# Attention and feed-forward layer on eight cores: the first x tiles and the values' and keys' weights in one DMA queue, the first values in column halves

## Chip, cores and metric

The kernel runs on all eight cores of one Trainium2 chip, each with its own share of the work and no exchange between them. The metric is the device time of the slowest core in microseconds (us), smaller being better.

## The reference

One transformer layer on x of shape (4, 2048, 2048), float32. First attention with grouped keys and values (32 query heads, 8 key and value heads of 64):

```
h = layernorm(x)
q = h @ Wq + bq;  k = h @ Wk + bk;  v = h @ Wv + bv
x = x + softmax(q k^T / 8) v @ Wo + bo
```

Then a gated feed-forward part on layernorm(x) with integer weights that are turned to floats by (w - 128) * scale: x = x + (silu(h Wg^T) * (h Wu^T)) Wd^T. Only the opening of the attention part is touched by the change: layernorm, the transposes, the values and the keys.

## The kernel before, in words

Each core has one batch and 1024 of its queries, but needs keys and values of all 2048 tokens. It reads x as 16 tiles of 128 tokens by 2048 columns, float32, 1 MB each, in the order given by ORDER (the core's tiles 8 to 15 first, then 0 to 7); below, tile g or x g is the g-th in that order. Program text is emitted once, in Python, into one list of instructions for each engine; each engine works through its list in order, and all waits are written out by hand on semaphores.

A tile passes these helpers. `ld_x` (L286) issues the load of x into one of four slots (`XT`), waiting until the tile four before it has been normalised. `stats1` (L313) takes the mean and variance on VectorE and calls `rstd` (L298), two small ScalarE activations. `norm1` (L322) writes normalised bf16 on VectorE and so frees the x slot. `tr1` (L326) transposes the 128 by 2048 tile in 16 TensorE transposes into PS_D, and `trev` (L345) has ScalarE copy both halves to SBUF (`HT`). `vproj` (L351) multiplies one tile by the values' weights WV in 16 matmuls of 512 columns (tile 0: in two column halves of 256, each behind its own half of WV), into alternating halves of PS_A. `vev` (L371) adds the bias on VectorE, writing the values. `kproj` (L381) multiplies one quarter of the keys' weights, WK(m), by four tiles at a time into PS_B, `kev` (L394) evicts on ScalarE.

SyncE's queue (hardware-generated) has all loads of x. GpSimd's queue (software-generated) has the loads that cast float32 to bf16: WV in two halves of 2 MB read and 1 MB written (L276), then a memset of ones in the values' array (L278), then WK in four pieces of 1 MB read and 0.5 MB written (L432). Before x2, SyncE waits for the first half of WV; before WK, GpSimd waits for x3.

The order of the work is written out from L427. After the opening (tile 0 up to its values) comes a loop over g of 16 rounds (L443): transposes of tile g+1, values of tile g, eviction of g-1, normalisation of g+2, statistics of g+3, load of g+6, and from g = 4 on one key product kproj(g-4). At g = 12 the first four pieces of the query weights are requested on GpSimd. After the loop come the last key products and the first query tiles (`q_first`, L468), then attention and the feed-forward part.

Of the kernel before, what the change touches and what calls it, by code (L numbers as in the profile page):

```python
# [16 lines left out]
P = 128  # L17
# [7 lines left out]
KB = 1024  # L25
# [16 lines left out]
def build_program():  # L42
    nc = bass.Bass("TRN2", target_bir_lowering=False)

    xt = nc.dram_tensor("xt", [S, D], F32, kind="ExternalInput")
# [20 lines left out]
    with ExitStack() as ctx:  # L66
# [10 lines left out]
        def bfv(off, cols):  # L77
            return vb[:, off // 2: off // 2 + cols]
# [22 lines left out]
        for _s in (["XDC", "XDI", "BOB", "WV0", "WV1"]  # L101
                   + ["WK%d" % i for i in range(4)]
                   + ["XD%d" % i for i in range(4)]
                   + ["WQ%d" % i for i in range(4)]
                   + ["WO%d" % i for i in range(4)]
                   + ["XC%d" % i for i in range(4)]
                   + ["X2C%d" % i for i in range(4)]
                   + ["XR%d" % i for i in range(5)]
                   + ["X2O%d" % i for i in range(5)]
                   + ["RW0", "RW1", "RW2", "RW3", "HSP", "HRL0", "HRL1", "HRL2",  # L110
                      "DS0", "DS1", "DWC0", "DWC1", "PE", "ACT", "DVE", "GP"]
                   + ["RG%d" % i for i in range(13)]
                   + ["XL%d" % i for i in range(2)]
                   + ["P%s%d" % (k, i) for k in "VTC" for i in range(4)]
                   + ["O%s%d" % (k, i) for k in "XYZ" for i in range(4)]
                   + ["OT%d" % i for i in range(4)]
                   + ["OV%d" % i for i in range(4)]):
            SEM[_s] = ctx.enter_context(nc.semaphore(_s))

        PE = SEM["PE"]  # L120
        ACT = SEM["ACT"]
# [7 lines left out]
        def y_dma(sname, out, in_):  # L129
            s = SEM[sname]  # L130
            EL["y"].append(lambda e, o=out, i=in_:
                           e.dma_start(o, i).then_inc(s, 16))
            DC[sname] += 16
            return DC[sname]

        def g_dma(sname, out, in_):
            s = SEM[sname]
            EL["g"].append(lambda e, o=out, i=in_:
                           e.dma_start(o, i).then_inc(s, 16))
            DC[sname] += 16  # L140
            return DC[sname]
# [7 lines left out]
        def t_wait(sem, val):  # L149
            _wait(EL["t"], sem, val)  # L150
# [7 lines left out]
        def y_wait(sem, val):  # L158
            _wait(EL["y"], sem, val)

        def g_wait(sem, val):
            _wait(EL["g"], sem, val)

        def mm(out, l, r, start, stop, inc=False, skip=False):
            if inc:
                C['pe'] += 1
                EL["t"].append(lambda e, o=out, ll=l, rr=r, a=start, b=stop, k=skip:
                               e.matmul(o, ll, rr, start=a, stop=b,  # L168
                                        skip_group_check=k).then_inc(PE, 1))
            else:  # L170
                EL["t"].append(lambda e, o=out, ll=l, rr=r, a=start, b=stop, k=skip:
                               e.matmul(o, ll, rr, start=a, stop=b,  # L172
                                        skip_group_check=k))
            return C['pe']
# [36 lines left out]
        def g_op(name, *args):  # L211
            C['gp'] += 1
            EL["g"].append(lambda e, n=name, a=args:
                           getattr(e, n)(*a).then_inc(GP, 1))
            return C['gp']
# [4 lines left out]
        def HT(b, c):  # L220
            return bfv((HT_KB[b] + c) * KB, 512)
# [13 lines left out]
        def WK(m):  # L235
            return bfv((98 + 4 * m) * KB, D)
# [8 lines left out]
        def XT(g):  # L245
            return f32v(XT_KB[g % 4] * KB, D)
# [21 lines left out]
        def half(ps, i):  # L268
            return ps[:, (i % 2) * 512:(i % 2) * 512 + 512]
# [3 lines left out]
        s_wait(DVE, C['dve'])  # L273
        s_act(mv[7][:, 2:3], epsb[:], AF.Ln, inc=True)
        xd_ident = y_dma("XDI", identb[:], ident_d[:])
        wd_wv = [g_dma("WV%d" % h, bfv((114 + 8 * h) * KB, 4096), wv[h, :, :])  # L276
                 for h in range(2)]
        gp_ones = g_op("memset", bfv(32 * KB, 16 * 1024)  # L278
                       .rearrange("p (t n) -> p t n", t=128)[:, :, 64:128], 1.0)

        ORDER = [8, 9, 10, 11, 12, 13, 14, 15, 0, 1, 2, 3, 4, 5, 6, 7]
        xd_x, dve_mv, act_r, dve_n, pe_tr = {}, {}, {}, {}, {}
        ev0, ev1, pe_v, dve_v1, pe_k, act_k = {}, {}, {}, {}, {}, {}
        xd_consts = [0, 0]

        def ld_x(g):  # L286
            y_wait(DVE, dve_n.get(g - 4, 0))
            xd_x[g] = ("XD%d" % (g % 4), y_dma(
                "XD%d" % (g % 4), XT(g), xt[ORDER[g] * P:(ORDER[g] + 1) * P, :]))
            if g == 3:  # L290
                y_dma("XDC", bvbb[:], bvb[:])
                xd_consts[1] = y_dma("XDC", bk2b[:], bk2[:])
            if g == 9:
                y_dma("XDC", bq2b[:], bq2[:])
                y_dma("XDC", gs2b[:], gs2[:])
                xd_consts[0] = y_dma("XDC", us2b[:], us2[:])
# [16 lines left out]
        def stats1(g):  # L313
            v_wait(*xd_x[g])
            for c in range(4):
                v_op("bn_stats", bns[g % 8][:, c * 6:(c + 1) * 6],
                     XT(g)[:, c * 512:(c + 1) * 512], inc=True)
            dve_mv[g] = v_op("bn_aggr", mv[g % 8][:, 0:2], bns[g % 8][:],
                             inc=True, chain=True)
            rstd(g)  # L320

        def norm1(g):  # L322
            v_wait(PE, pe_tr.get((g - 3, 1), 0))
            normalise(g, HB(g), XT(g))

        def tr1(g):  # L326
            if g == 0:
                t_wait("XDI", xd_ident)
            t_wait(DVE, dve_n[g])
            for h in range(2):  # L330
                if g:
                    t_wait(ACT, (ev0, ev1)[h][g - 1])
                for c in range(8):
                    c8 = h * 8 + c
                    t_trans(PS_TR[:, h * 1024 + c * P:h * 1024 + (c + 1) * P],
                            HB(g)[:, c8 * P:(c8 + 1) * P], inc=(c == 7))
                pe_tr[(g, h)] = C['pe']
# [12 lines left out]

        def vproj(g):  # L351
            b, bt = divmod(ORDER[g], 4)
            t_wait(DVE, dve_v1.get(g - 2, 0))
            t_wait(ACT, ev1[g])
            if g == 0:

                for h in range(2):
                    t_wait("WV%d" % h, wd_wv[h])
                    for c in range(16):
                        mm(PS_A[:, h * 256:(h + 1) * 256],  # L360
                           HT(b, c)[:, bt * P:(bt + 1) * P], WV[:, h, c, :],
                           start=(c == 0), stop=(c == 15),
                           inc=(h == 1 and c == 15))
            else:
                for c in range(16):
                    mm(half(PS_A, g).rearrange("p (h n) -> p h n", h=2),
                       HT(b, c)[:, bt * P:(bt + 1) * P], WV[:, :, c, :],
                       start=(c == 0), stop=(c == 15), inc=(c == 15))
            pe_v[g] = C['pe']

        def vev(g):  # L371
            if g == 0:
                v_wait("XDC", xd_consts[1])
            v_wait(PE, pe_v[g])
            dve_v1[g] = v_op(
                "tensor_add",
                V128(ORDER[g]).rearrange("p (k n) -> p k n", k=8)[:, :, 0:64],
                half(PS_A, g).rearrange("p (k n) -> p k n", k=8),
                bvbb.rearrange("p (k n) -> p k n", k=8), inc=True)

        def kproj(i):  # L381
# [41 lines left out]
                    ps[hh * 64:(hh + 1) * 64, :],  # L423
                    bq2b[hh * 64:(hh + 1) * 64, qmi(k):qmi(k) + 1], inc=(hh == 1))

        ld_x(0)
        ld_x(1)  # L427
        y_wait("WV0", wd_wv[0])
        ld_x(2)
        ld_x(3)  # L430
        g_wait(*xd_x[3])
        wd_wk = [g_dma("WK%d" % m, WK(m), wk[m, :, :]) for m in range(4)]  # L432
        stats1(0)
        norm1(0)
        ld_x(4)
        tr1(0)
        trev(0)
        vproj(0)
        stats1(1)
        norm1(1)  # L440
        ld_x(5)
        stats1(2)
        for g in range(16):  # L443
            if g + 1 < 16:
                tr1(g + 1)
                trev(g + 1)
            if g:
                vproj(g)
            if g >= 1:
                vev(g - 1)  # L450
            if g + 2 < 16:
                norm1(g + 2)
            if g + 3 < 16:
                stats1(g + 3)
            if g + 6 < 16:
                ld_x(g + 6)
            if g >= 4:
                kproj(g - 4)
                kev(g - 4)
            if g == 12:  # L460
                g_wait(PE, C['pe'])
                for k in range(4):
                    ld_wq(k)
# [1361 lines left out]
```

## Time and profile before

| | us |
|---|---|
| median of 3 runs | 1991.2 |
| lowest and highest run | 1989.4 and 2236.76 |
| profiled execution, span of the slowest core (core 1) | 1991.5 |
| the eight cores' spans | 1987.2 to 1991.5 |
| TensorE busy in the span | 1918.2 (96%) |

The profile is of one execution. It gives each instruction's start and duration by engine (PE is TensorE, DVE VectorE, ACT ScalarE, POOL GpSimd, SPq SyncE's queue), what ended the idle time ahead of it, and the time from a DMA's issue to its landing. The granted clock of TensorE is a share of 2.4 GHz: 1.00 is 2.4 and 0.50 is 1.2 GHz. The DMA share is how much of the 16 data engines' time was used, and GB/s what they wrote, so that a load cast from float32 to bf16 counts with half of what it reads. Most lines carry the number of a recording helper, so instructions are told apart by tile and shape.

### The profile page before, as it was taken

What the parts mean: (1) busy time and instruction counts of PE and PEld (TensorE: products, weight loads), DVE (VectorE), ACT (ScalarE), POOL (GpSimd) and SP (SyncE); (2) the same over time, 40 slices, a digit from 0 to 9 for tenths busy, and PEclk for the clock granted to TensorE, in tenths of its full rate; (3) what the DMA queues carried; (4) which work ended last, traced back from release to release, by engine and by line L of the source; (5) the groups of instructions that cost most, each with busy time, mean ns of one, the idle gap of its engine ahead of it and who ended that gap; (6) DMA issues with size and microseconds to landing.
All of it is one profiled execution on the core that took longest, in us unless ns stands there. A gap on an engine that the chain in (4) does not pass through costs nothing.

```text
span 1991.5 us, 38380 instructions; the slowest of 8 cores (1987.2 to 1991.5 us)
## 1 busy us (share of the span) xinstructions
PE 1918.2 (96%) x13456; PEld 897.9 (45%) x13456; DVE 1268.1 (64%) x2081; ACT 1099.3 (55%) x1243; POOL 170.4 (9%) x265
## 2 busy tenths in 40 slices
PE   5999899999999999999999999999999999999998
PEld 3544444444444445444444444444444444444443
DVE  5623566666666667666666666666666565778677
ACT  2425798988888873544444444444444362526250
POOL 2001111110001100000100000000001000001010
PEclk8999999999999999999999999999999999999999
DMA  9527633342135427888888877777778698578967
GB/s 243 188 43 126 114 70 73 73 80 55 44 65 92 112 76 223 154 158 152 149 148 153 142 131 131 139 129 128 127 130 135 136 298 237 186 224 252 280 206 222
DMA packets 83176, 290.16 MB, mean 146 GB/s; under 512 B 11056, under 2 KB 11056, under 8 KB 69040
## 3 DMA queue, kind: packets, MB, share of 16 engines
q0 software_dynamic: 22080, 148.91, 44.7%
q1 hardware_dynamic: 60912, 138.81, 21.5%
q8 instruction: 114, 1.87, 0.4%
q14 instruction: 70, 0.57, 0.1%
HBM read 394.64 MB, written 60.82 MB: 229 GB/s over the span
## 4 chain that ended last, share of the span: by engine, by line
PE 90%; DVE 4%; DMA 4%; issue 2%; ACT 0%; DVEq 0%; ACTq 0%; SPq 0%; POOLq 0%
PE PS_B L172 23%; PE PS_D L172 21%; PE PS_C L172 19%; PE PS_A L172 18%; DVE arena L206 3%; PE PS_C L168 3%; PE PS_A L168 3%; PE PS_B L168 2%; DMA arena<-wq 2%; PE PS_D L183 1%; DMA arena<-wv 1%; PE PS_D L168 1%; DVE arena L208 1%; DMA arena<-xt 0%; DMA arena<-dws 0%
## 5 line engine op out<-in xcount | busy, mean ns | idle before, releaser
L206 DVE TENSOR_TENSOR arena<-arena 128x1024 bf16<-128x1024 bf16 (+4 forms) x1192 | 621.6, 551 | 140.9 <-ACT arena L193 78.6
L172 PE MATMUL PS_B<-arena 128*128 128x512 bf16 (+1 forms) x2461 | 540.9, 358 | 2.7 <-DVE arena L206 2.3
L172 PE MATMUL PS_D<-arena 128*64 128x256 bf16 (+2 forms) x4646 | 510.4, 302 | 31.2 <-DVE arena L206 26.2
L193 ACT ACTIVATE arena<-arena 128x1024 bf16<-128x1024 bf16 x416 | 416.3, 1049 | 205.9 <-PE PS_C L168 95.3
L172 PE MATMUL PS_C<-arena 128*128 128x512 bf16 (+1 forms) x2131 | 465.0, 354 | 3.5 <-DVE arena L206 2.6
L172 PE MATMUL PS_A<-arena 128*128 128x512 bf16 (+2 forms) x2009 | 432.3, 354 | 10.0 <-DMA arena<-wv 6.5
L193 ACT ACTIVATE arena<-PS_B 128x1024 bf16<-128x1024 f32 (+1 forms) x203 | 194.0, 955 | 267.9 <-PE PS_B L168 265.1
L172 PEld LDWEIGHTS PS_B<-arena 128*128 128x128 bf16 (+1 forms) x2461 | 216.6, 97 | 273.7 <-issue 45.8
L172 PEld LDWEIGHTS PS_D<-arena 128*64 128x64 bf16 (+2 forms) x4646 | 221.3, 102 | 239.8 <-issue 171.8
L172 PEld LDWEIGHTS PS_C<-arena 128*128 128x128 bf16 (+1 forms) x2131 | 183.8, 97 | 233.8 <-issue 43.2
L172 PEld LDWEIGHTS PS_A<-arena 128*128 128x128 bf16 (+1 forms) x2009 | 173.2, 98 | 223.4 <-issue 53.3
L193 ACT ACTIVATE arena<-PS_C 128x1024 bf16<-128x1024 f32 (+1 forms) x202 | 192.9, 955 | 30.0 <-PE PS_C L168 22.7
L193 ACT ACTIVATE arena<-PS_A 128x1024 bf16<-128x1024 f32 (+1 forms) x175 | 177.0, 1013 | 30.1 <-PE PS_A L168 26.3
L168 PE MATMUL PS_C<-arena 128*128 128x512 bf16 (+1 forms) x469 | 159.2, 339 | 0.0
L168 PE MATMUL PS_A<-arena 128*128 128x512 bf16 (+2 forms) x419 | 140.0, 334 | 0.0
L206 DVE COPY arena<-PS_D 128x512 f32<-128x512 f32 (+1 forms) x65 | 44.9, 691 | 141.0 <-PE PS_D L168 139.7
L168 PE MATMUL PS_B<-arena 128*128 128x512 bf16 (+1 forms) x367 | 120.7, 329 | 0.0
L206 DVE RECIPROCAL arena<-arena 64x256 f32<-64x256 f32 x64 | 111.7, 1745 | 6.6
L206 DVE TENSOR_TENSOR arena<-PS_A,arena 128x512 f32<-128x512 f32 (+1 forms) x106 | 73.8, 698 | 66.0 <-PE PS_A L168 66.0
L168 PE MATMUL PS_D<-arena 128*32 128x256 bf16 (+1 forms) x570 | 100.5, 287 | 0.0
L206 DVE TENSOR_TENSOR arena<-PS_C,arena 128x512 f32<-128x512 f32 (+1 forms) x48 | 33.8, 710 | 88.1 <-PE PS_C L168 88.1
L193 ACT ACTIVATE arena<-arena,gs2b 128x512 bf16<-128x512 f32 x64 | 46.2, 722 | 63.4 <-DVE arena L206 63.4
(48 smaller groups left out, 945.7 us busy)
## 6 DMA issues: line engine op xcount, KB each, us to landing
arena<-dws SPq DMA_DIRECT2D x288, 256.0 KB, 6.1
arena<-gwt POOLq DMA_DIRECT2D x32, 1024.0 KB, 10.7
arena<-uwt POOLq DMA_DIRECT2D x32, 1024.0 KB, 10.3
dws<-dwt POOLq DMA_DIRECT2D x64, 512.0 KB, 12.7
arena<-xt SPq DMA_DIRECT2D x16, 1024.0 KB, 12.0
arena<-wq POOLq DMA_DIRECT2D x32, 512.0 KB, 6.5
arena<-wo POOLq DMA_DIRECT2D x6, 2048.0 KB, 23.5
arena<-xt SPq DMA_DIRECT2D x32, 256.0 KB, 5.3
```

Source lines behind the costliest of these rows:

```text
L168: e.matmul(o, ll, rr, start=a, stop=b, skip_group_check=k).then_inc(PE, 1))
L172: e.matmul(o, ll, rr, start=a, stop=b, skip_group_check=k))
L183: e.transpose(o, i, identb[:]))
L193: e.activation(o, i, f, bias=b, scale=s)
L206: getattr(e, n)(*a).then_inc(DVE, 1))
L208: EL["v"].append(lambda e, n=name, a=args: getattr(e, n)(*a))
```

## The change

x0 to x3 move from SyncE's queue to GpSimd's, in the order x0, x1, WV half 0, x2, x3, WV half 1, and the memset of ones follows them. x4 with WK0 and WK1, and x5 with WK2 and WK3, follow in GpSimd's queue, each group behind the normalisation of tile 0 and of tile 1. x6 and later stay on SyncE. SyncE's wait on WV and GpSimd's on x3 are gone. Values of tiles 0 to 3 are made in two column halves, the first halves as the tiles come, the second ones together behind WV half 1, in four banks (tiles 0 and 1 in PS_A, 2 and 3 in PS_C). The loop starts at g = 4; its rounds are as before.

```diff
-        def ld_x(g):
-            y_wait(DVE, dve_n.get(g - 4, 0))
-            xd_x[g] = ("XD%d" % (g % 4), y_dma(
-                "XD%d" % (g % 4), XT(g), xt[ORDER[g] * P:(ORDER[g] + 1) * P, :]))
-            if g == 3:
-                y_dma("XDC", bvbb[:], bvb[:])
-                xd_consts[1] = y_dma("XDC", bk2b[:], bk2[:])
+        def ld_x(g, q="XD", wait=y_wait, dma=y_dma):
+            wait(DVE, dve_n.get(g - 4, 0))
+            xd_x[g] = ("%s%d" % (q, g % 4), dma(
+                "%s%d" % (q, g % 4), XT(g), xt[ORDER[g] * P:(ORDER[g] + 1) * P, :]))
...
         def vproj(g):
             b, bt = divmod(ORDER[g], 4)
-            t_wait(DVE, dve_v1.get(g - 2, 0))
+            t_wait(DVE, dve_v1.get(g - 2 if g > 5 else g - 4, 0))
             t_wait(ACT, ev1[g])
+            for c in range(16):
+                mm(v_bank(g).rearrange("p (h n) -> p h n", h=2),
+                   HT(b, c)[:, bt * P:(bt + 1) * P], WV[:, :, c, :],
+                   start=(c == 0), stop=(c == 15), inc=(c == 15))
+            pe_v[g] = C['pe']
+
+        def v_bank(g):
+            return half(PS_C if g in (2, 3) else PS_A, g)
+
+        def vhalf(g, h):
+            b, bt = divmod(ORDER[g], 4)
+            if h == 0:
+                t_wait(ACT, ev1[g])
             if g == 0:
...
+                t_wait("WV%d" % h, wd_wv[h])
+            for c in range(16):
+                mm(v_bank(g)[:, h * 256:(h + 1) * 256],
+                   HT(b, c)[:, bt * P:(bt + 1) * P], WV[:, h, c, :],
+                   start=(c == 0), stop=(c == 15), inc=(h == 1 and c == 15))
             pe_v[g] = C['pe']
...
-        ld_x(0)
-        ld_x(1)
-        y_wait("WV0", wd_wv[0])
-        ld_x(2)
-        ld_x(3)
-        g_wait(*xd_x[3])
-        wd_wk = [g_dma("WK%d" % m, WK(m), wk[m, :, :]) for m in range(4)]
-        stats1(0)
-        norm1(0)
-        ld_x(4)
-        tr1(0)
-        trev(0)
-        vproj(0)
-        stats1(1)
-        norm1(1)
-        ld_x(5)
-        stats1(2)
-        for g in range(16):
+        def ld_wv(h):
+            return g_dma("WV%d" % h, bfv((114 + 8 * h) * KB, 4096), wv[h, :, :])
+
+        wd_wv, wd_wk = [], []
+        ld_x(0, "XG", g_wait, g_dma)
+        ld_x(1, "XG", g_wait, g_dma)
+        wd_wv.append(ld_wv(0))
+        ld_x(2, "XG", g_wait, g_dma)
+        ld_x(3, "XG", g_wait, g_dma)
+        wd_wv.append(ld_wv(1))
+        gp_ones = g_op("memset", bfv(32 * KB, 16 * 1024)
+                       .rearrange("p (t n) -> p t n", t=128)[:, :, 64:128], 1.0)
+        y_dma("XDC", bvbb[:], bvb[:])
+        xd_consts[1] = y_dma("XDC", bk2b[:], bk2[:])
+        for g in range(4):
+            stats1(g)
+            norm1(g)
+            if g < 2:
+                ld_x(g + 4, "XG", g_wait, g_dma)
+                for m in (2 * g, 2 * g + 1):
+                    wd_wk.append(g_dma("WK%d" % m, WK(m), wk[m, :, :]))
+            else:
+                ld_x(g + 4)
+            tr1(g)
+            trev(g)
+            if g:
+                vhalf(g - 1, 0)
+        vhalf(3, 0)
+        for g in range(4):
+            vhalf(g, 1)
+            vev(g)
+            if g == 0:
+                stats1(4)
+                norm1(4)
+                ld_x(8)
+            if g == 2:
+                stats1(5)
+                norm1(5)
+                ld_x(9)
+        tr1(4)
+        trev(4)
+        stats1(6)
+        for g in range(4, 16):
             if g + 1 < 16:
                 tr1(g + 1)
                 trev(g + 1)
-            if g:
-                vproj(g)
-            if g >= 1:
+            vproj(g)
+            if g > 4:
                 vev(g - 1)
...
-            if g >= 4:
-                kproj(g - 4)
-                kev(g - 4)
+            kproj(g - 4)
+            kev(g - 4)
```

## Rows read from the trace of the kernel before

**Rows 1.** Spans and mean granted TensorE clock by core.
```profile
core 1: 1991.5 us, clock 0.992
```
**Rows 2.** The page: busy us, share of the span, instructions.
```profile
PE 1918.2 (96%) x13456; PEld 897.9 (45%) x13456; DVE 1268.1 (64%) x2081; ACT 1099.3 (55%) x1243; POOL 170.4 (9%) x265
```
**Rows 3.** Stretches: length, busy by engine (xcount), clock, DMA share, GB/s.
```profile
33.80:41.00 7.20, 7.20 (x34) 3.79 (x35) 6.80 (x12) 2.40 (x5) 0.39 (x1) 0.60 1.01 258
...
49.60:163.30 113.70, 113.61 (x657) 56.68 (x655) 48.37 (x74) 35.40 (x58) 2.65 (x5) 1.00 0.40 102
```
**Rows 4.** The chain that ended last: start, us, what.
```profile
171.60 39.32 DMA arena<-wq
```
**Rows 5.** Timeline of TensorE: start, us, instruction, [idle before, releaser].
```profile
26.13 3.33 PE L172 MATMUL PS_A<-arena 128*128 128x256 bf16 x15 [3.92 <-DMA arena<-wv]
...
33.80 0.91 PE L183 MATMUL PS_D<-identb,arena 128*128 128x128 bf16 x7 [3.34 <-DVE arena L206]
...
41.82 3.40 PE L172 MATMUL PS_A<-arena 128*128 128x512 bf16 x15
...
49.62 0.55 PE L183 MATMUL PS_D<-identb,arena 128*128 128x128 bf16 x7
```
**Rows 6.** Timeline of VectorE in the opening.
```profile
9.10 2.47 DVE L206 BATCH_NORM_STATS2 bns<-arena 128x6 f32<-128x512 f32 x4 [7.91 <-DMA arena<-xt]
...
12.73 1.35 DVE L206 TENSOR_SCALAR arena<-arena,mv 128x2048 bf16<-128x2048 f32 x1 [0.79 <-ACT mv L193]
18.77 2.47 DVE L206 BATCH_NORM_STATS2 bns<-arena 128x6 f32<-128x512 f32 x4 [4.70 <-DMA arena<-xt]
...
28.53 2.47 DVE L206 BATCH_NORM_STATS2 bns<-arena 128x6 f32<-128x512 f32 x4 [4.78 <-DMA arena<-xt]
...
36.20 0.68 DVE L206 TENSOR_TENSOR arena<-PS_A,bvbb 128x512 bf16<-128x512 f32 x1
```
**Rows 7.** Timeline of GpSimd, and of SyncE's queue (its first issue).
```profile
1.57 1.23 POOL L139 DMA_DIRECT2D arena<-wv  x2 [0.87 <-POOLq L43]
2.78 6.95 POOL L214 MEMSET arena<- 128x8192 bf16 x1
...
120.53 2.12 POOL L139 DMA_DIRECT2D arena<-wq  x4 [86.33 <-PE PS_D L180]
...
1.06 0.39 SPq L132 DMA_DIRECT2D identb<-ident  x1
```
**Rows 8.** DMA share, 40 slices of 0.1 us: 120 to 124, then 1 to 5.
```profile
DMA  0000000000000000000000009993333092998999
...
DMA  0000000000155108900748902939999999596059
```
**Rows 9.** Stretches of 2 us, columns as in rows 3.
```profile
20.00:22.00 2.00, 2.00 (x11) 1.20 (x9) 1.51 (x4) 0.29 (x1) 0.00 (x0) 1.00 0.99 160
...
26.00:28.00 2.00, 1.87 (x9) 1.34 (x10) 0.00 (x0) 0.00 (x0) 0.00 (x0) 0.50 0.98 340
...
46.00:48.00 2.00, 2.00 (x15) 1.05 (x13) 1.65 (x4) 1.34 (x4) 0.00 (x0) 1.00 1.00 268
...
126.00:128.00 2.00, 2.00 (x16) 1.06 (x14) 0.00 (x0) 0.12 (x1) 0.00 (x0) 1.00 1.11 137
```
**Rows 10.** Issues and us to landing: x6, x7, then WK0 to WK2.
```profile
L132 SPq DMA_DIRECT2D arena<-xt x1: 328/328/328, 33.6 to 33.6; - x1
...
DMA to landing us min/median/max: 12.1/12.1/12.1
...
L132 SPq DMA_DIRECT2D arena<-xt x1: 328/328/328, 38.5 to 38.5; - x1
...
DMA to landing us min/median/max: 13.2/13.2/13.2
...
L139 POOL DMA_DIRECT2D arena<-wk x3: 528/535/1187, 31.4 to 32.5; - x3
...
DMA to landing us min/median/max: 11.1/16.9/22.5
```

More of the change, by code:

```diff
@@ L103, in build_program @@
                    + ["XD%d" % i for i in range(4)]
+                   + ["XG%d" % i for i in range(4)]
                    + ["WQ%d" % i for i in range(4)]
@@ L275, in build_program @@
         xd_ident = y_dma("XDI", identb[:], ident_d[:])
[L276 to L279, printed above, removed]
         ORDER = [8, 9, 10, 11, 12, 13, 14, 15, 0, 1, 2, 3, 4, 5, 6, 7]
@@ L352, in vproj @@
             b, bt = divmod(ORDER[g], 4)
-            t_wait(DVE, dve_v1.get(g - 2, 0))
+            t_wait(DVE, dve_v1.get(g - 2 if g > 5 else g - 4, 0))
             t_wait(ACT, ev1[g])
-            if g == 0:
[L357 to L368, printed above, removed]
+            for c in range(16):
[9 more added lines that the diff above has]
+                t_wait(ACT, ev1[g])
+            if g == 0:
+                t_wait("WV%d" % h, wd_wv[h])
[3 more added lines that the diff above has]
+                   start=(c == 0), stop=(c == 15), inc=(h == 1 and c == 15))
             pe_v[g] = C['pe']
@@ L377, in vev @@
                 V128(ORDER[g]).rearrange("p (k n) -> p k n", k=8)[:, :, 0:64],
-                half(PS_A, g).rearrange("p (k n) -> p k n", k=8),
+                v_bank(g).rearrange("p (k n) -> p k n", k=8),
                 bvbb.rearrange("p (k n) -> p k n", k=8), inc=True)
```

## The prediction

> **What bounds the kernel now.** I read the cores first, then the busy shares, then busy time by stretch, then the waits and timelines of the opening. All eight cores end within a few us of each other and core 1 ends last, at 1991.5 us [rows 1]; every step below is on core 1. TensorE is busy for 96% of the span [rows 2], so time can come only from where it isn't. From 49.6 to 163.3 us it is busy 113.61 of 113.70 us [rows 3]: in that stretch no wait of another engine costs anything. Behind it the chain runs into a load of query weights [rows 4], which GpSimd by the code issues only when TensorE has finished a query tile, so what follows hangs on TensorE's own progress and moves with it. The opening is different. TensorE waits for the values' weights (its second half of tile 0 starts at 26.13), then for tile 2's normalised x (33.80), and only then runs on [rows 5].
>
> So there is one point to watch: the transposes of tile 5, tr1(5), at 49.62 us [rows 5]. They are the first instructions of loop round g = 4, and from there on both programs issue the same work in the same order on TensorE (tr1(5), vproj(4), kproj(0), tr1(6) and so on). The new time is the old one plus the shift of tr1(5), plus whatever is late or cold behind it.
>
> **Part 1: x0 to x3, WV, then x4, WK0, WK1, x5, WK2, WK3 in GpSimd's queue.** Removed are SyncE's wait on WV0 and GpSimd's wait on x3. Added are six more issues on GpSimd ahead of the memset: 1.23 us for two [rows 7], so about 0.6 each, 2.5 more in all; the memset of 6.95 us moves from 2.8 to about 5.2 and ends at 12.2. GpSimd then waits for tile 0's normalisation (about 14.6), so the memset hides; its only reader is the attention stage after 163 us. If the issues took twice as long the memset would end at 16, and x4 is still 15 us from its turn in the queue. Nothing below zero here.
>
> Start of the first transfer: GpSimd issued a load at 120.53 and the data engines begin near 122.4; SyncE issued at 1.06 (the identity) and they begin near 2.0 [rows 7, 8]. x0 goes out at about 1.57 in both, so its first byte comes 0.9 us later. x0 landed at 9.10 (start of its statistics) while WV's transfer was already in flight [rows 6]; alone it is a little quicker, so I keep 9.5. Statistics to normalised x take 9.10 to 14.08, 5.0 us a tile [rows 6]. x1, freed from WV0, lands near 12.5 instead of 18.77, x2 near 22 instead of 28.53. VectorE then normalises tile 0 by 14.5, tile 1 by 19.5, tile 2 by 27, tile 3 by 32.
>
> The Trainium skill ("DMA: Bandwidth & Descriptors", specifications table) puts the first byte at about 1 us from GpSimd and about 0.6 us from SyncE, a gap of 0.4 where these rows show 0.9; by the page every landing below would be 0.5 us earlier.
>
> **Part 2: when does x5 land?** This decides. The data engines are saturated through the opening (share 0.98 to 1.00 at 20, 26 and 46 us [rows 9]), so landings follow from how much stands ahead, not from which queue is used. Price of a transfer: x6 was issued at 33.6 and took 12.1, landing at 45.7; x7 at 38.5 plus 13.2 is 51.7 [rows 10]. WK0, WK1, WK2, issued at 31.4, 32.0 and 32.5, landed at 42.5, 48.9 and 55.0 [rows 10]. So in 6.0 us one x tile and one WK piece pass side by side: 3.0 us each. x alone at 340 GB/s gives 1.05 MB / 340 = 3.1 us, and WV alone at 160 GB/s written gives 6.6 us for a half [rows 9].
>
> Ledger: at 51.7 the old kernel had moved x0 to x7, both WV halves, WK0, WK1 and (51.7 - 48.9) / 6.1 = 46% of WK2. In the new queue x5 stands behind x0 to x4, WV, WK0 and WK1. x6 and x7 go through SyncE's queue after tile 2 and tile 3 are normalised, at 27 and 32 us, so both pass before x5. That is the old set without the piece of WK2: 51.7 - 1.4 + 0.9 (late start) = 51.2. x8 too: it is issued after tile 4 is normalised. x4 is three transfers and part of x7 ahead of x5, near 41 (bounds 38 and 42); tile 4's statistics stand behind vev(0) on VectorE, done by 40; so tile 4 is normalised near 46 and x8 goes out. With the 1:1 sharing of rows 10 x8 passes fully beside x5: 54.2. Before it could be used an x tile lagged its landing by some 0.4. I take 53.5 for the start of tile 5's statistics, nearer the upper end (bounds 51.2 and 54.6). Then 5.0 on VectorE and ScalarE: tr1(5) at 58.6 instead of 49.62, a shift of **+9.0 us**.
>
> The Trainium skill (same page, "Issuing engines are not separate DMA queues", and arbitration under "Queues, rings and completion order") says that all issuers share the same 16 engines, which take turns between queues packet by packet. By that rule putting loads in one queue adds no bandwidth, and SyncE's x6 to x8 push in beside it. It agrees with rows 10 and speaks against this change; without such sharing the outcome would be rival B.
>
> **Part 3: halves of values in four banks.** TensorE can now do the first column halves of tiles 0 to 3 before WV1 lands (near 33), and the first value round of tiles 2 and 3 needs no VectorE eviction. One value tile costs 3.4 us in 15 matmuls [rows 5]; 32 matmuls of 256 columns instead of 16 of 512 stream the same columns, at most 0.1 us a tile more. All of it (four tiles, 14 us warm) lies ahead of tr1(5), and TensorE has room: first halves and tr1(3) until about 36, second halves until about 43, tr1(4) 46.5 to 47.4. Then it stands still for about 11 us with vproj(4) ready behind tr1(5) in its own order. VectorE's evictions (0.68 each [rows 6]) are hidden in the same gap. So the early work buys nothing while x5 is late. Were x5 in time, this part would be worth what rival A gives.
>
> **Part 4: the clock.** After its 3.34 us of idleness at 33.80 TensorE ran at 1.2 GHz, seven transposes in 0.91 us, and the stretch 33.8 to 41.0 had a mean clock of 0.60 [rows 3, 5]: 0.8 of 7.2 us at half speed, 5.8 us, a loss of 2.9. That lay ahead of 49.62 and is not carried by it. The new gap of 11 us precedes tr1(5), so the loss comes on top: 0 if the clock stays up, 2.9 as in that row; I take +2.4.
>
> **Behind it.** Tile 6 and 7 have landed by then; VectorE needs vev(3), statistics and normalisation of 6, some 5 us, beside vproj(4) and kproj(0) (7 us): hidden. WK1 has landed before x5; WK2 and WK3 follow within 7 us and are wanted 15 us and more later. Sum: 9.0 + 2.4 = +11.4 on the profiled 1991.5 us, a time that stands 0.3 above the median 1991.2. Forecast 1991.2 + 11.4 = about 2002.5; its own bounds: +6.7 with 0.9 of clock gives 1999, +10.1 with 2.9 gives 2004.
>
> **Rivals.**
> A, faster: one queue in order serves so well that x5 is normalised when TensorE has finished tile 4. Break-even is x5's statistics starting at 49.6 - 5.0 = 44.6. tr1(5) could then start near 46, a shift of -3.6: 1987.5. For it: x alone moves at 340 GB/s [rows 9] and the early value work is really saved. Against: it needs nine us less than the ledger with engines already saturated.
> B, no change: x6, x7 and x8 don't pass before x5, because the first queue keeps the engines or they are issued later. Then 51.2 - 6.0 = 45.2, tr1(5) at 50.6, clock about 1: 1993. Against: the even sharing in rows 10.
> C, slower than forecast: GpSimd's queue alone is less efficient. Query weights of WK's size moved at 137 GB/s, 0.52 MB / 137 = 3.8 us, instead of 3.0 [rows 9]. With ten of the units ahead of x5 costing 0.4 to 0.8 more: +4 to +8, so 2008.
>
> **How the numbers follow.** Forecast 0.62, A 0.12, B 0.14, C 0.12. Likeliest: 2002.5. The range 1987.5 to 2009 takes in A's value and most of C. The whole effect is half a per cent; 2% is about what a measurement of this kernel can tell from no change: faster 0.01, within 0.97, slower 0.02 (a condition of C beyond anything in the rows).
>
> **What would show it.** Right: x1's statistics start near 14.5 and x2's near 22; a gap of about 11 us on TensorE before tile 5's transposes, ended by VectorE, whose own wait ends with a DMA of x near 53; half clock behind it; then the same unbroken stretch, ending near 174 instead of 163. Wrong: tr1(5) before 50, or the gap at another place (WV1, WK0), or a tail that takes back the shift.

## The result, and the profile after

The changed kernel takes 2005.1 us (median of 4 runs, 2003.8 to 2006.1) against 1991.5 us (median of 4) before: a ratio of 1.0065, interval 1.005 to 1.008. It is slower by two thirds of a per cent, as forecast (2002.5, a rise of 11.4; measured 13.6, or 13.9 against 1991.2, the median of the three executions before that count). Executions in which some cores ran at a visibly lower clock for long stretches (one of the four before, 2236.8 us) are left out of every ratio and rise here, but a few that are only some 20 us too long stay in: one of six with x5 first, three of six with x6 late, one of nine with x0 and x1 on SyncE, and one of the thirty of the kernel before that four of these kernels are compared with. The two profiled executions, core 2 after and core 1 before, are 2003.2 and 1991.5 us long, a difference of 11.7.

The timeline of GpSimd, core 2, which ended last:

```profile
1.60 1.22 POOL L140 DMA_DIRECT2D arena<-xt  x2 [0.90 <-POOLq L43]
...
4.89 6.96 POOL L215 MEMSET arena<- 128x8192 bf16 x1
15.51 0.53 POOL L140 DMA_DIRECT2D arena<-xt  x1 [3.66 <-DVE arena L207]
...
20.63 0.53 POOL L140 DMA_DIRECT2D arena<-xt  x1 [3.53 <-DVE arena L207]
...
132.54 2.12 POOL L140 DMA_DIRECT2D arena<-wq  x4 [110.31 <-PE PS_D L181]
```

It answers to [rows 7]: the memset is hidden, x4 and x5 are requested as soon as tiles 0 and 1 are normalised, and the first query weights are requested 12 us later than before (120.53). The timeline of VectorE, which answers to [rows 6]:

```profile
9.96 2.47 DVE L207 BATCH_NORM_STATS2 bns<-arena 128x6 f32<-128x512 f32 x4 [8.77 <-DMA arena<-xt]
...
14.86 2.46 DVE L207 BATCH_NORM_STATS2 bns<-arena 128x6 f32<-128x512 f32 x4
...
23.07 2.47 DVE L207 BATCH_NORM_STATS2 bns<-arena 128x6 f32<-128x512 f32 x4 [3.01 <-DMA arena<-xt]
...
40.15 0.69 DVE L207 TENSOR_TENSOR arena<-PS_A,bvbb 128x512 bf16<-128x512 f32 x1 [6.86 <-PE PS_A L169]
40.75 2.46 DVE L207 BATCH_NORM_STATS2 bns<-arena 128x6 f32<-128x512 f32 x4
...
53.78 2.47 DVE L207 BATCH_NORM_STATS2 bns<-arena 128x6 f32<-128x512 f32 x4 [6.87 <-DMA arena<-xt]
```

Tiles 1 and 2 do come 4 and 5.5 us earlier. But tile 5's statistics wait 6.87 us for x5 and begin at 53.78. Its request went out at 20.63; the issues of x5 and of x6, x7 and x8, each with its time to landing:

```profile
L140 POOL DMA_DIRECT2D arena<-xt x1: 532/532/532, 20.6 to 20.6; - x1
...
DMA to landing us min/median/max: 33.1/33.1/33.1
...
L133 SPq DMA_DIRECT2D arena<-xt x1: 327/327/327, 28.1 to 28.1; - x1
DMA to landing us min/median/max: 11.6/11.6/11.6
...
L133 SPq DMA_DIRECT2D arena<-xt x1: 327/327/327, 33.4 to 33.4; - x1
DMA to landing us min/median/max: 12.9/12.9/12.9
...
L133 SPq DMA_DIRECT2D arena<-xt x1: 327/327/327, 45.8 to 45.8; - x1
DMA to landing us min/median/max: 11.1/11.1/11.1
```

x6 and x7, requested 7 and 13 us after x5, land at 39.7 and 46.3, ahead of x5 at 53.7. The timeline of TensorE, which answers to [rows 5], and three stretches (columns as in [rows 3]):

```profile
45.98 0.55 PE L184 MATMUL PS_D<-identb,arena 128*128 128x128 bf16 x7 [0.70 <-DVE arena L207]
...
59.01 0.91 PE L184 MATMUL PS_D<-identb,arena 128*128 128x128 bf16 x7 [11.98 <-DVE arena L207]
...
60.67 5.26 PE L173 MATMUL PS_A<-arena 128*128 128x512 bf16 x15
```

```profile
46.90:59.00 12.10, 0.13 (x3) 0.02 (x1) 4.34 (x8) 2.19 (x4) 0.00 (x0) 0.66 0.99 255
59.00:66.20 7.20, 7.13 (x33) 3.82 (x35) 6.31 (x11) 2.57 (x5) 0.00 (x0) 0.62 0.48 165
66.20:175.20 109.00, 108.42 (x612) 54.16 (x622) 42.85 (x65) 32.83 (x54) 2.65 (x5) 1.00 0.29 79
```

A gap of 12 us, then 7 us with a mean clock of 0.62, then the same unbroken stretch as before. Over the eight cores the median start of tile 5's transposes went from 49.3 to 58.8 us, a shift of 9.5; the step from tile 5's to tile 6's transposes from 7.8 to 9.8, two more; and the first request for query weights, the last point of the opening that can be compared, from 120.2 to 131.7, a shift of 11.5.

### The profile page after: what moved, and what is told of

It reads as the page before. It is cut to its first block, busy times and chain, and to the rows that moved or that the text cites. A ratio compares the mean times of both kernels' runs of the same rounds, so it can differ in the third digit from the quotient of the medians.

```text
span 2003.2 us, 38217 instructions; the slowest of 8 cores (1992.6 to 2003.2 us)
## 1 busy us (share of the span) xinstructions
PE 1888.3 (94%) x13249; PEld 903.2 (45%) x13504; DVE 1268.8 (63%) x2081; ACT 1098.6 (55%) x1243; POOL 173.4 (9%) x271
## 4 chain that ended last, share of the span: by engine, by line
PE 83%; ACT 5%; DVE 4%; DMA 4%; issue 3%; DVEq 0%; ACTq 0%; POOLq 0%
PE PS_B L173 22%; PE PS_C L173 18%; PE PS_D L173 17%; PE PS_A L173 16%; ACT arena L194 5%; DVE arena L207 3%; PE PS_C L169 3%; PE PS_A L169 3%; PE PS_B L169 2%; DMA arena<-xt 2%; DMA arena<-wq 2%; PE PS_D L184 1%; PE PS_D L169 1%; DVE arena L209 1%; DVE bns L207 0%
## 5 line engine op out<-in xcount | busy, mean ns | idle before, releaser
L173 PE MATMUL PS_B<-arena 128*128 128x512 bf16 (+1 forms) x2412 | 533.6, 357 | 5.0 <-DVE arena L207 2.3
L173 PE MATMUL PS_D<-arena 128*64 128x256 bf16 (+2 forms) x4512 | 485.5, 299 | 55.7 <-DVE arena L207 20.6
L173 PE MATMUL PS_C<-arena 128*128 128x512 bf16 (+2 forms) x2152 | 466.5, 351 | 5.1 <-DVE arena L207 2.6
L173 PE MATMUL PS_A<-arena 128*128 128x512 bf16 (+2 forms) x1964 | 419.9, 351 | 4.0 <-DVE arena L207 2.7
L173 PEld LDWEIGHTS PS_C<-arena 128*128 128x128 bf16 (+1 forms) x2193 | 189.9, 97 | 235.2 <-issue 44.3
L173 PEld LDWEIGHTS PS_A<-arena 128*128 128x128 bf16 (+1 forms) x1995 | 171.7, 98 | 210.5 <-issue 44.9
L169 PE MATMUL PS_C<-arena 128*128 128x512 bf16 (+2 forms) x471 | 159.7, 339 | 0.7
L169 PE MATMUL PS_A<-arena 128*128 128x512 bf16 (+2 forms) x417 | 139.3, 334 | 0.5
L207 DVE COPY arena<-PS_D 128x512 f32<-128x512 f32 (+1 forms) x65 | 44.9, 691 | 143.1 <-PE PS_D L169 141.4
L169 PE MATMUL PS_B<-arena 128*128 128x512 bf16 (+1 forms) x367 | 120.4, 328 | 0.3
L194 ACT ACTIVATE arena<-arena,gs2b 128x512 bf16<-128x512 f32 x64 | 46.2, 722 | 63.5 <-DVE arena L207 63.5
## 6 DMA issues: line engine op xcount, KB each, us to landing
arena<-gwt POOLq DMA_DIRECT2D x32, 1024.0 KB, 10.6
```

Source lines behind the costliest of these rows:

```text
L169: e.matmul(o, ll, rr, start=a, stop=b, skip_group_check=k).then_inc(PE, 1))
L173: e.matmul(o, ll, rr, start=a, stop=b, skip_group_check=k))
L194: e.activation(o, i, f, bias=b, scale=s)
L207: getattr(e, n)(*a).then_inc(DVE, 1))
```

## The experiments

Each kernel differs in a few lines from the changed one. All of them ran on one chip, together with the kernel before, and each ratio is against that. The table gives medians over the eight cores of one profiled execution: the start of tile 5's transposes (tr5) and the first request for query weights (wq). The rise is the median time of the executions that count, less that of the kernel before beside them.

| kernel | tr5 us | wq us | rise us | ratio to before, interval |
|---|---|---|---|---|
| before | 49.3 | 120.2 | | |
| changed | 58.8 | 131.7 | 13.9 | 1.0065, 1.005 to 1.008 |
| x5 first | 51.9 | 125.0 | 6.7 | 1.0046, 1.0017 to 1.0075 |
| x6 late | 51.9 | 125.1 | 16.3 | 1.0091, 1.0047 to 1.0134 |
| values of tile 4 first | 67.1 | 132.6 | 14.1 | 1.0066, 1.0046 to 1.0087 |
| the same, ScalarE mended | 58.5 | 128.8 | 9.9 | 1.0041, 1.0011 to 1.0071 |
| queues alone | 55.3 | 128.3 | 9.1 | 1.0041, 1.0021 to 1.0061 |
| computation alone | 57.9 | 131.3 | 10.7 | 1.0046, 1.0015 to 1.0077 |
| TensorE kept busy | 58.3 | 129.4 | 11.4 | 1.0058, 1.0042 to 1.0074 |
| x5 first, VectorE mended | 50.2 | 122.7 | 3.6 | 1.0022, 1.0011 to 1.0034 |
| VectorE mended for tile 4 | 59.9 | 133.2 | 13.7 | 1.0067, 1.0045 to 1.0088 |
| order of need | 46.6 | 118.0 | -0.6 | 0.9988, 0.9963 to 1.0013 |
| the same, x0 and x1 on SyncE | 46.8 | 118.2 | -1.2 | 1.0003, 0.9965 to 1.0040 |

The intervals are about as wide as the differences between neighbours, so the verdicts rest mainly on the places in the traces. The rises go the same way as these places: without x6 late, all eleven lie between 0.4 us under and 2.4 us over the shift of the request for query weights.

### x5 ahead of the keys' weights

```diff
             if g < 2:
                 ld_x(g + 4, "XG", g_wait, g_dma)
-                for m in (2 * g, 2 * g + 1):
-                    wd_wk.append(g_dma("WK%d" % m, WK(m), wk[m, :, :]))
             else:
                 ld_x(g + 4)
+            if g == 1:
+                for m in range(4):
+                    wd_wk.append(g_dma("WK%d" % m, WK(m), wk[m, :, :]))
```

> The changed kernel with one difference: x5 is requested ahead of all four pieces of the keys' weights. Theory (x5 lands late because WK0, WK1 and SyncE's x6 to x8 pass before it): x5 lands about 43 to 45 instead of 53.4. The next bound is then VectorE, where tile 5's statistics stand behind vev(2), at about 47, so the transposes of tile 5 start near 52 instead of 59.3, the gap ahead of them shrinks from 12 to about 5 us, and the time is 1996 to 1998 (before 1991.5, changed 2005.1). Rival (the gap has to do with GpSimd's queue as such, its rate or its start, not with the order in it): x5 moves by 3 us at most and the time stays within 2 us of 2003. Rival (the keys' weights are needed as early as the change has them): kproj(0) waits for WK0 and the time stays above 2000.

x5 lands at 44.9 instead of 53.5 (medians over the cores), and the transposes of tile 5 start at 51.9 (expected 52). The rise is 6.7 us, a little above the 4.5 to 6.5 that the expectation comes to, and the ratio 1.0046. VectorE's and TensorE's timelines of core 2:

```profile
46.46 0.68 DVE L207 TENSOR_TENSOR arena<-PS_C,bvbb 128x512 bf16<-128x512 f32 x1
47.05 2.46 DVE L207 BATCH_NORM_STATS2 bns<-arena 128x6 f32<-128x512 f32 x4
```

```profile
52.27 0.91 PE L184 MATMUL PS_D<-identb,arena 128*128 128x128 bf16 x7 [5.02 <-DVE arena L207]
```

The statistics of tile 5 now start right behind the eviction, with no wait for a DMA. So the order inside the queue is worth 7 us, and the next bound is VectorE's program order, at the place that was named. kproj(0) doesn't wait for WK0.

### x6 held back until x5 has landed

```diff
             else:
+                if g == 2:
+                    y_wait(*xd_x[5])
                 ld_x(g + 4)
```

> The changed kernel with one difference: SyncE requests x6 (and so x7, x8) only when x5 has landed. Theory (the two queues share the data engines packet by packet, so x6 to x8 take about 3 us each from x5): x5 lands about 44 to 45 instead of 53.4, the transposes of tile 5 start near 52, bounded by VectorE's order as in the kernel with x5 first, time 1996 to 1998. Rival (a transfer of the first queue isn't slowed by the second one): x5 still lands after 51 and the time is 2004 or more, since x6 comes late as well.

VectorE's and TensorE's timelines of core 5:

```profile
46.84 2.46 DVE L207 BATCH_NORM_STATS2 bns<-arena 128x6 f32<-128x512 f32 x4
```

```profile
52.05 0.91 PE L184 MATMUL PS_D<-identb,arena 128*128 128x128 bf16 x7 [5.02 <-DVE arena L207]
```

x5 lands at 45.0 over the cores, the transposes of tile 5 start at 51.9 and the first query weights are requested at 125.1. Its ratio and rise in the table say little, for the reason given with the result; the median of its three shortest executions is 6.2 us above before. In the trace the theory holds: nothing ahead of x5 in its own queue was changed, only the second queue's loads beside it, and x5 landed 8.5 us and the transposes of tile 5 came 6.9 us earlier, until the same bound of VectorE.

### Values of tile 4 ahead of tile 5's transposes

```diff
+            if g == 4:
+                vproj(g)
+                kproj(0)
+                kev(0)
             if g + 1 < 16:
                 tr1(g + 1)
                 trev(g + 1)
-            vproj(g)
             if g > 4:
+                vproj(g)
                 vev(g - 1)
...
-            kproj(g - 4)
-            kev(g - 4)
+            if g > 4:
+                kproj(g - 4)
+                kev(g - 4)
```

> The changed kernel with one difference: in round 4 the values of tile 4 and the first key product, both ready, stand ahead of the transposes of tile 5 on TensorE. Theory (the cost is TensorE standing still in its own order behind x5): the two products, 7 us, move into the gap; x5 lands at 53 as before; but the copies of tile 5's transposes stand behind the statistics of tile 6 on ScalarE (about 62.5), so the transposes of tile 6 start near 64.5 instead of 69.4: 5 us gained, time about 2000. Rival (the time is set by VectorE's chain of statistics and normalisations behind x5, not by TensorE): the gain is 1 us or less, 2004 to 2005.

Neither: no gain (1.0066), and not for the rival's reason. TensorE and ScalarE of core 2:

```profile
57.48 6.24 PE L173 MATMUL PS_A<-arena 128*128 128x512 bf16 x15 [11.27 <-ACT arena L194]
```

```profile
54.92 0.29 ACT L194 ACTIVATE mv<-mv,epsb 128x1 f32<-128x1 f32 x1 [11.47 <-DVE mv L207]
...
55.42 1.92 ACT L194 ACTIVATE arena<-PS_D 128x1024 bf16<-128x1024 bf16 x2
```

The values of tile 4 now wait 11.27 us for ScalarE. It copies tile 4's transposes (done on TensorE at 46.2) only at 55.42, since the two small activations of tile 5's statistics stand ahead of the copies in its order and wait for x5. In the changed kernel ScalarE of core 2 shows the same order, so tile 4 was not ready there either:

```profile
56.72 0.29 ACT L194 ACTIVATE mv<-mv,epsb 128x1 f32<-128x1 f32 x1 [12.45 <-DVE mv L207]
...
57.21 1.92 ACT L194 ACTIVATE arena<-PS_D 128x1024 bf16<-128x1024 bf16 x2
```

### The same, with tile 5's statistics behind the copies

```diff
-            if g == 2:
-                stats1(5)
-                norm1(5)
-                ld_x(9)
         tr1(4)
         trev(4)
+        stats1(5)
+        norm1(5)
+        ld_x(9)
```

> The kernel with the values of tile 4 and the first key product ahead of the transposes of tile 5, and with one more difference: the statistics of tile 5 stand behind the copies of tile 4's transposes, so that ScalarE no longer holds those copies back. Theory (what stopped that kernel was ScalarE's order, not TensorE's): values of tile 4 start near 47 to 48 instead of 57.5, the transposes of tile 6 near 64 to 65 instead of 69, time 4 to 6 us below the changed kernel. Rival (the tail behind x5 on VectorE sets the time): transposes of tile 6 at 68 or later, the time that of the changed kernel.

The values of tile 4 start at 48.85 on core 4 (expected 47 to 48) and tile 6's transposes at a median of 63.6 (expected 64 to 65), both near. The request for query weights comes 2.9 us earlier than in the changed kernel, not 5, and the ratio is 1.0041. TensorE of core 4:

```profile
48.85 5.08 PE L173 MATMUL PS_A<-arena 128*128 128x512 bf16 x15 [1.73 <-ACT arena L194]
...
63.90 0.91 PE L184 MATMUL PS_D<-identb,arena 128*128 128x128 bf16 x7 [4.10 <-ACT arena L194]
...
65.62 5.30 PE L173 MATMUL PS_A<-arena 128*128 128x512 bf16 x15
```

Two shorter gaps are left, and on core 4 TensorE ran slowly again behind each (5.08 and 5.30 instead of 3.40). Behind the first, 1.73 us on every core, it did so on three of the eight cores, behind the second on all. Filling the gap brought tile 6's transposes 5 us earlier and the clock behind them took 2 of these back.

### The two halves of the change, each alone

Queues of the changed kernel, computation of the kernel before:

```diff
-        for g in range(4):
-            stats1(g)
-            norm1(g)
...
+        tr1(0)
+        trev(0)
+        vhalf(0, 0)
+        vhalf(0, 1)
...
+        for g in range(16):
             if g + 1 < 16:
                 tr1(g + 1)
                 trev(g + 1)
+            if g:
+                vproj(g)
```

> The queues of the changed kernel with the order of computation of the kernel before (whole values of tile g after the transposes of tile g+1, two banks, tile 0 in halves). Theory (everything waits for x5, the column halves and banks neither gain nor cost): transposes of tile 5 again near 59, time 2003 to 2007. Rival (the column halves are what costs, through VectorE idling until the second halves are done): VectorE gets to tile 4 earlier, the transposes of tile 5 come near 50 and the time is 1990 to 1996.

Between the two: transposes of tile 5 at 55.3, query weights at 128.3, ratio 1.0041. TensorE's and VectorE's timelines of core 5:

```profile
32.70 3.32 PE L173 MATMUL PS_A<-arena 128*128 128x256 bf16 x15 [8.78 <-DMA arena<-wv]
```

```profile
51.04 2.47 DVE L207 BATCH_NORM_STATS2 bns<-arena 128x6 f32<-128x512 f32 x4 [5.21 <-DMA arena<-xt]
```

The second half of tile 0 now waits for the second half of WV until 32.70, against 26.13 before [rows 5], a wait that the column halves of the changed kernel cover. Behind it come the eviction of tile 0 and only then the normalisation of tile 3, so SyncE requests x7 at 40.6 instead of 33.4, and the statistics of tile 5 begin at 51.04, behind a wait for x. That fits the sharing of the engines: later loads in the second queue leave x5 more. The expectation had overlooked that this order moves SyncE's requests.

Queues of the kernel before, computation of the changed kernel:

```diff
-        ld_x(0, "XG", g_wait, g_dma)
-        ld_x(1, "XG", g_wait, g_dma)
-        wd_wv.append(ld_wv(0))
-        ld_x(2, "XG", g_wait, g_dma)
-        ld_x(3, "XG", g_wait, g_dma)
-        wd_wv.append(ld_wv(1))
+        wd_wv = [ld_wv(0), ld_wv(1)]
+        ld_x(0)
+        ld_x(1)
+        y_wait("WV0", wd_wv[0])
+        ld_x(2)
+        ld_x(3)
...
+        g_wait(*xd_x[3])
+        wd_wk = [g_dma("WK%d" % m, WK(m), wk[m, :, :]) for m in range(4)]
         for g in range(4):
             stats1(g)
             norm1(g)
-            if g < 2:
-                ld_x(g + 4, "XG", g_wait, g_dma)
-                for m in (2 * g, 2 * g + 1):
-                    wd_wk.append(g_dma("WK%d" % m, WK(m), wk[m, :, :]))
-            else:
-                ld_x(g + 4)
+            ld_x(g + 4)
```

> The other half of the change alone: queues as in the kernel before, computation in the order of the changed kernel (halves, four banks). Theory (the order of computation costs by itself, since tile 4's statistics stand behind the eviction of tile 0's second half, and tile 5's behind tile 2's): transposes of tile 5 near 56 instead of 49.6 with a gap of some 5 us ahead of them, time 7 to 10 us above before. Rival (the queue order is the whole cost): transposes of tile 5 within 2 us of 49.6 and the time within 3 us of before.

VectorE of core 0:

```profile
46.06 0.69 DVE L207 TENSOR_TENSOR arena<-PS_A,bvbb 128x512 bf16<-128x512 f32 x1 [7.15 <-PE PS_A L169]
46.67 2.46 DVE L207 BATCH_NORM_STATS2 bns<-arena 128x6 f32<-128x512 f32 x4
...
52.74 2.47 DVE L207 BATCH_NORM_STATS2 bns<-arena 128x6 f32<-128x512 f32 x4
```

Here no x is late. VectorE idles 7.15 us for tile 0's second half with tile 4's x at hand, and tile 5's transposes come at 57.9 (expected 56), query weights at 131.3: nearly as late as in the whole change. So each half alone costs 8 to 11 us in the opening, and since both delay the same tile they don't add up. The first costs it through a DMA. The second, by this timeline, costs it through VectorE's order; no run mends that order with the queues of the kernel before.

### TensorE kept busy through the gap

```diff
+        t_wait("WK0", wd_wk[0])
         for g in range(4, 16):
+            if g == 4:
+                for c in range(44):
+                    mm(PS_B[:, 0:512], WK(0)[:, 0:P], HT(ORDER[0] // 4, c % 16),
+                       start=True, stop=True)
             if g + 1 < 16:
                 tr1(g + 1)
```

> The changed kernel with 44 matmuls of 512 columns, whose result nobody reads, between the transposes of tile 4 and of tile 5, some 9.5 us of a gap of 12. Theory (part of the loss is the half clock behind the gap, since TensorE stands still): x5 and the start of tile 5's transposes stay as they are, near 59, but the clock is full there, values of tile 4 take 3.4 instead of 4.6 to 5.3 us, the transposes of tile 6 come 7.8 to 8.5 us behind those of tile 5 instead of 9.0 to 10.4, and the time falls by 1.5 to 2.5 us. Rival (the half clock isn't on the path): no change within 1 us.

The added wait on WK0 is there because the added matmuls read it. TensorE of core 2, then of core 5:

```profile
46.90 9.44 PE L173 MATMUL PS_B<-arena 128*128 128x512 bf16 x43
58.33 0.55 PE L184 MATMUL PS_D<-identb,arena 128*128 128x128 bf16 x7 [1.99 <-DVE arena L207]
...
59.22 3.40 PE L173 MATMUL PS_A<-arena 128*128 128x512 bf16 x15
```

```profile
58.91 0.55 PE L184 MATMUL PS_D<-identb,arena 128*128 128x128 bf16 x7 [3.39 <-DVE arena L207]
...
60.04 4.84 PE L173 MATMUL PS_A<-arena 128*128 128x512 bf16 x15
```

On five cores, which had been idle for 2.15 us or less, the values of tile 4 ran at full clock and the step to tile 6 was 7.8 us. On the three that had been idle for longer (2.24, 2.64 and 3.39 us) it was 9.5; core 5, the last of these, shows the half clock arriving after the first transposes. The request for query weights came 2.3 us earlier (129.4), and the ratio is 1.0058 with an interval that overlaps that of the change. The clock term is real and of the expected size in the trace.

### VectorE's order, with x5 early and with x5 late

```diff
         vhalf(3, 0)
+        stats1(4)
+        norm1(4)
+        ld_x(8)
+        stats1(5)
+        norm1(5)
+        ld_x(9)
...
```

These lines are added to the kernel with x5 first; the same six leave the loop of the second halves below.

> The kernel with x5 ahead of the keys' weights, with one more difference: on VectorE the statistics and normalisation of tiles 4 and 5 stand ahead of the evictions of the halves (and three small constants are loaded one tile later). Theory (with x5 early, VectorE's order is the bound at 52): tile 4's statistics start at about 39.5, tile 5's at 44.5, its transposes at 49.5, 2.5 us before those of the kernel with x5 first alone, clock half for less, time 3 to 5 us below it and 0 to 2 us from before. Rival (x5 itself still binds, at 45 or later): transposes of tile 5 at 51 or later, a gain under 1.5 us.

50.2, between theory and rival: 122.7 for the query weights, 2.3 us earlier than with x5 first alone, and a rise of 3.6 us, 3.1 below that kernel but not within the expected 2 of before. On core 0 VectorE waits for x5 again:

```profile
40.12 2.47 DVE L207 BATCH_NORM_STATS2 bns<-arena 128x6 f32<-128x512 f32 x4 [6.04 <-DMA arena<-xt]
...
46.67 2.47 DVE L207 BATCH_NORM_STATS2 bns<-arena 128x6 f32<-128x512 f32 x4 [1.58 <-DMA arena<-xt]
```

SyncE's x6 and x7 still pass beside x4 and x5.

With x5 as late as in the change and the first three of those lines alone:

> The changed kernel with VectorE's order mended for tile 4 alone (its statistics and normalisation ahead of the first eviction), x5 as late as the change has it. Theory (x5 is the bound, VectorE's order only the next one): transposes of tile 4 start 0.5 to 1.5 us earlier, those of tile 5 at 58 to 59.5 as before, time within 1.5 us of the changed kernel. Rival (VectorE's idle time ahead of the first eviction is what delays tile 5): transposes of tile 5 come 4 us earlier or more.

59.9 instead of 58.8, query weights at 133.2, ratio 1.0067. VectorE of core 0:

```profile
55.63 2.47 DVE L207 BATCH_NORM_STATS2 bns<-arena 128x6 f32<-128x512 f32 x4 [8.76 <-DMA arena<-xt]
```

VectorE's order is worth nothing while x5 is late, as the theory has it. The statistics of tile 4 start 1.5 us earlier (38.9 instead of 40.4 over the cores), but its transposes don't (45.6 in both), against the expectation, since they stand behind the second halves on TensorE. Tile 5 is 1.1 us later: x8, whose request follows the normalisation of tile 4, goes out about 1.5 us earlier, and x5 lands at 54.6 instead of 53.5. That fits the sharing of the data engines; no run tests it alone.

### The order of need, with both bounds lifted

```diff
-            if g < 2:
-                ld_x(g + 4, "XG", g_wait, g_dma)
-                for m in (2 * g, 2 * g + 1):
-                    wd_wk.append(g_dma("WK%d" % m, WK(m), wk[m, :, :]))
-            else:
-                ld_x(g + 4)
+            ld_x(g + 4, "XG", g_wait, g_dma)
+            if g > 0:
+                wd_wk.append(g_dma("WK%d" % (g - 1), WK(g - 1), wk[g - 1, :, :]))
...
         vhalf(3, 0)
+        stats1(4)
+        norm1(4)
+        ld_x(8, "XG", g_wait, g_dma)
+        wd_wk.append(g_dma("WK3", WK(3), wk[3, :, :]))
+        stats1(5)
+        norm1(5)
+        ld_x(9)
...
```

As above, the old places of these statistics, normalisations and loads in the loop of the second halves are gone, and three small constants are loaded one tile later.

> The changed kernel's idea with both bounds lifted: one queue in the order x4, x5, WK0, x6, WK1, x7, WK2, x8, WK3 behind WV1, and on VectorE the statistics and normalisation of tiles 4 and 5 ahead of the evictions of the halves. Theory: x5 lands near 38, tile 5 is normalised by 45, its transposes start at 46 to 48 (before 49.6) without a gap over 1 us, and the time is 2 to 4 us below before (ratio 0.998 to 0.999). Rival (one software queue is too slow or too late for this in any order): transposes of tile 5 after 50, ratio above 1.000.

VectorE and TensorE of core 2:

```profile
35.69 2.47 DVE L207 BATCH_NORM_STATS2 bns<-arena 128x6 f32<-128x512 f32 x4 [2.70 <-DMA arena<-xt]
...
40.58 2.46 DVE L207 BATCH_NORM_STATS2 bns<-arena 128x6 f32<-128x512 f32 x4
```

```profile
46.69 0.55 PE L184 MATMUL PS_D<-identb,arena 128*128 128x128 bf16 x7 [0.82 <-ACT arena L194]
```

Tile 5's statistics start 13 us earlier than in the change, its transposes at 46.6 instead of 49.3 before, query weights at 118.0 instead of 120.2. A single software queue can serve the opening. The 2 to 4 us expected at the end are not shown: the ratio, 0.9988 with 1 inside its interval and a median 0.6 us below, doesn't tell it from the kernel before.

With x0 and x1 back on SyncE and the memset ahead of WV0:

> The kernel in the order of need, with x0 and x1 taken back to SyncE's queue and the memset placed ahead of the first weights on GpSimd. Theory (GpSimd's queue starts about 1 us later than SyncE's): statistics of tile 0 start near 8.5 instead of 9.5 to 10, those of tile 1 near 13.5, tile 5's transposes up to 1 us earlier, the time 0 to 1 us below that of the kernel in the order of need. Rival (the start doesn't matter, the weights do): no earlier transposes of tile 5, since WV0 starts at about 10.5 in both.

```profile
8.71 2.47 DVE L207 BATCH_NORM_STATS2 bns<-arena 128x6 f32<-128x512 f32 x4 [7.52 <-DMA arena<-xt]
```

This is core 1. Over the cores tile 0 does start 1.2 us earlier than in the order of need (8.5 and 9.6), but tile 5's transposes don't (46.8 and 46.6), so the rival holds: GpSimd's later start is real and costs nothing there.

## Why the prediction was right, and where not

**The place** was right: the first late item is x5, the gap ends with VectorE whose own wait ends with x, and what follows is unchanged. x5 first and x6 late each remove it.

**The ledger** was right. Tile 5's statistics were forecast at 53.5 and began at 53.78; its transposes at 58.6, measured 59.01 on the core that ended last and 58.8 over the cores. The start 0.9 us later fits too: 9.96 forecast as 9.5. The ledger's x8 was taken to pass fully ahead of x5; it landed at 56.9, after x5 at 53.7, so it passed only in part. If it moved evenly from its request at 45.8 on, some 70% of it had passed by then, and the ledger gives 51.2 + 2.1 = 53.3 (an estimate). The 0.4 us that the prediction put between a landing and its use is not there: x5 landed at 53.7 and was used at 53.78.

**The clock** was forecast at +2.4 and measured at +2.0 over the cores (the step from tile 5 to tile 6, 9.8 instead of 7.8), 2.6 on core 2.

**The sum** was 11.4; the opening shows 11.5 and the profiled spans 11.7. The medians differ by 13.6. The difference is one of executions: in every execution counted in the table for which both are listed, the time is 1.5 to 1.7 us more than the span of the slowest core, so the execution profiled before, with a span of 1991.5, took about 1993.0 in all (an estimate), 1.5 above its median, while the one profiled after took 2004.7, 0.4 under its own. 11.7 + 1.5 + 0.4 is 13.6. The prediction's "a time that stands 0.3 above the median" compares a span with a time; its forecast starts from the median and isn't moved by that. Ten of the eleven rises compared above are 0.7 to 2.4 us above the shift of the request for query weights; whether that comes from the one profiled execution before or from a small further cost behind the opening is open.

**Part 3 is the step that failed**, in two places that didn't move the time, which is luck. "vproj(4) ready behind tr1(5) in its own order" was wrong: ScalarE held back the copies of tile 4's transposes until x5's statistics, and with TensorE's order mended alone nothing was gained. And the early work of the halves was said to be worth what rival A gives if x5 were in time. It isn't: with x5 in time and the rest as in the change, the transposes of tile 5 start at 51.9, still 2.6 us later than before, and the computation alone costs 11 us in the opening, since VectorE stands 7 us before the first eviction. x5's lateness hid a second cost of nearly the same size. Rival A's start of tile 5's transposes (46) was nearly reached only with both mended, at 46.6, and its time of 1987.5, 3.7 us below before, by no kernel.

**Rival B** (the second queue doesn't push in) fell with x6 late. **Rival C** fell: x5 came within 0.5 us of the ledger, where a slower queue of GpSimd would have made it 4 to 8 us later.

## What to carry to other kernels

When loads move into one queue in an order of need, write down what the first consumer of each position is and what other queues will put beside it; with the data engines at full share, as here, every position ahead of an item costs its whole transfer (about 3 us each in this opening). An early result is only as early as the in-order engines between it and its consumer: look at VectorE's and ScalarE's order too, since a small activation waiting for a late tile (0.29 us here) held everything behind it for some 9 us. And compare each half of a change alone: two costs on the same tile hide each other.

## What the runs showed of the hardware

TensorE's half clock can come after a gap has ended. In the kernel kept busy, core 5 was idle for 3.39 us, ran its first seven transposes in 0.55 us, at 2.4 GHz (granted clock 1.00 from 58.9 to 59.4, 0.61 from 59.4 to 60.0), and only then took 4.84 us for the values that core 2, idle for 1.99 us, did in 3.40. A gap's price is paid by the work behind it, and a shorter gap than the one of 12 us cost as much: after about 5 us of idleness with x5 first, the step from tile 5 to tile 6 was still 9.4 to 10.6 us instead of 7.8. Nor does the length of a gap alone settle it: with ScalarE mended, all eight cores were idle for 1.73 us ahead of the values of tile 4, and three of them then took 5.08 us for these and five 3.40.

The two queues share the data engines: x5, with 31.3 to 33.1 us from request to landing in the change, needed 24.0 to 25.3 when SyncE's loads were held back, with nothing changed in its own queue.
